# Attention plus mixture of experts on one core: another order of TensorE's work, routing moved between the first attention steps, first norm split over two engines

**Profile.** One profiled execution on the slowest core, in us unless ns is written; L12 is line 12 of the kernel. 1 busy time (PEld: TensorE's weight loads), 2 busy tenths in 40 slices (PEclk: granted clock), 3 DMA queues, 4 the chain that ended last, 5 costly groups with the idle time before them and its releaser, 6 DMA issues. The chain is left out here.

```text
span 741.3 us, 37473 instructions
## 1 busy us (share of the span) xinstructions
PE 594.9 (80%) x13771; PEld 489.6 (66%) x13772; DVE 588.0 (79%) x1243; ACT 500.9 (68%) x1014; POOL 403.6 (54%) x575
## 2 busy tenths in 40 slices
PE   0464068999999999999999876499999999999600
PEld 0242046777777777777777665389999999999500
DVE  3874975788898889888987885698888988898455
ACT  0474016687778778777876778289888988899500
POOL 5510053566666666666665664156666766667600
PEclk9876558999999999999999999799999999999955
DMA  8864135365556555655564547023333333323199
GB/s 247 339 185 144 41 108 163 113 182 144 164 157 185 153 149 161 178 142 161 168 179 128 164 117 203 2 64 86 86 86 90 85 85 86 87 81 85 47 351 325
DMA packets 158032, 106.01 MB, mean 143 GB/s; under 512 B 18098, under 2 KB 148538, under 8 KB 157980
## 3 DMA queue, kind: packets, MB, share of 16 engines
q1 hardware_dynamic: 140292, 82.79, 39.2%
q0 software_dynamic: 8640, 17.84, 7.4%
q10 hardware_dynamic: 9048, 4.66, 2.1%
HBM read 60.27 MB, written 44.71 MB: 142 GB/s over the span
## 5 line engine op out<-in xcount | busy, mean ns | idle before, releaser
L922 DVE TENSOR_REDUCE shift<-wide 128x4 f32<-128x1024 f32 (+1 forms) x192 | 194.4, 1042 | 41.5 <-PE wide L1110 41.2
L628 POOL DMA_INDIRECT parts_dram<-o_T,dest x142 | 149.6, 1054 | 80.7 <-DVE dest L1019 40.0
L681 ACT ACTIVATE probs<-wide 128x1024 f32<-128x1024 f32 x160 | 160.1, 1023 | 30.0 <-PE wide L1110 26.6
L583 POOL DMA_INDIRECT x_slots<-send,send_i x128 | 131.8, 1030 | 83.7 <-POOL send_i L578 37.0
L742 ACT ACTIVATE probs<-wide,b_all 128x256 f32<-128x256 f32 x284 | 117.7, 466 | 16.1 <-PE wide L1268 13.7
L1268 PE MATMUL wide<-lgT,xnT_all 128*128 128x256 f16 x852 | 106.3, 275 | 0.8 <-DVE lgT L1024 0.8
L1009 DVE TENSOR_TENSOR probs<-probs 128x512 f16<-128x512 f32 x142 | 98.4, 693 | 6.8 <-ACT probs L748 3.4
L1142 PE MATMUL wide<-max_k,max_q 32*64 32x192 f16 (+3 forms) x2048 | 74.0, 239 | 21.5 <-DVE packed_i L913 13.4
L1268 PEld LDWEIGHTS wide<-lgT,xnT_all 128*128 x852 | 81.2, 99 | 10.0 <-issue 1.2
L1158 PE MATMUL bank_head<-probs,v_pair 128*32 128x256 f32 (+3 forms) x2048 | 76.5, 301 | 2.8 <-ACT v_pair L713 2.8
L1158 PEld LDWEIGHTS bank_head<-probs,v_pair 128*32 128x32 f32 x2048 | 57.0, 110 | 27.0 <-issue 9.3
(11 more groups left out here) (163 smaller groups left out, 1079.7 us busy)
## 6 DMA issues: line engine op xcount, KB each, us to landing
qk_rows<-split SPq DMA_DIRECT2D x96, 128.0 KB
x_slots<-fill SPq DMA_DIRECT2D x16, 585.0 KB, 8.2
xg<-x_slots SPq DMA_DIRECT2D x71, 130.0 KB, 2.2
max_q<-qk_rows SPq DMA_DIRECT2D x32, 256.0 KB
max_k<-qk_rows SPq DMA_DIRECT2D x32, 256.0 KB
score_q<-qk_rows SPq DMA_DIRECT2D x32, 256.0 KB
score_k<-qk_rows SPq DMA_DIRECT2D x32, 256.0 KB
xn_all<-parts_dram SPq DMA_DIRECT2D x8, 1024.0 KB, 12.2
```

Source lines behind the costliest of these rows:

```text
L583: pool.indirect_dma_start(out=x_slots, out_offset=bass.IndirectOffsetOnAxis(ap=send_i[:, u, c:c + 1], axis=0), in_=send[:, u, c, :], in_of ...
L628: pool.indirect_dma_start(out=parts_dram, out_offset=bass.IndirectOffsetOnAxis(ap=dest[:, done, t:t + 1].bitcast(U32), axis=0), in_=y[:, p ...
L681: act.activation(probs[:, u, :], ps[:, :], ACT.Exp, scale=SCALE).then_inc(empty, 1)
L922: V.tensor_reduce(shift[:, par, :, gs[0]:gs[-1] + 1, blk], seen, axis=AX.X, op=ALU.max, negate=True).then_inc(empty, 1)
```

**Starting point.**

| what | before |
|---|---|
| measured, median of 3 | 747.43 us |
| the profiled execution's own time | 743.24 us |
| span of its profile | 741.3 us |
| TensorE matmul busy | 594.9 us (80%) |
| VectorE busy | 588.0 us (79%) |
| ScalarE busy | 500.9 us (68%) |
| GpSimd busy | 403.6 us (54%) |

**Reference program.**

```python
x  = target                                   # 32 x 256 x 128, f32
xn = layernorm(x)                             # no gain, no bias
qkv = xn @ w_qkv                              # 16 heads of 8
attn = softmax(causal(q @ k.T / sqrt(8))) @ v
a  = layernorm(attn @ w_proj + b_proj + xn) * gamma + beta
p  = softmax(xn @ Wr.T)                       # 8 experts
top 2 of p per token, weights as in p
f  = sum over the two: p_e * (gelu(xn @ W1[e] + b1[e]) @ W2[e] + b2[e])   # hidden 512
out = x + a + f
```

**Modification.** The order of USES and its banks are new; sending starts one step later; picks, counting and places come after steps 2 and 3, and packing at step 34. The first waits for the whole route become waits for parts of it. Batch 0's projection moves in among the norm's groups. The norm is written straight to its place, three tiles of four by VectorE and one by GpSimd, with one copy of the transposes in place of two. The filling of the slots goes from SyncE's queue (16 transfers) to ScalarE's (4). On GpSimd a step is now: first pair of writes, sums, second pair, and the last waits until the step's scores s1 are in their bank.

```diff
-        SEND = 3
+        SEND = 4
         USES = [
-            ("head", "o", FINISH), ("wide0", "s2", SOFT), ("wide1", "m2", MAXIMA),
-            ("wide2", "s3", SOFT), ("misc", "oT", FINISH), ("wide0", "m3", MAXIMA),
-            ("wide1", "s1", SOFT), ("head", "shift", SHIFT), ("wide2", "m1", MAXIMA),
-            ("misc", "onT", FINISH), ("wide0", "s4", SOFT), ("wide1", "m5", MAXIMA),
-            ("misc", "proj", FINISH), ("wide2", "s0", SOFT), ("head", "v", SOFT),
-            ("wide0", "m0", MAXIMA), ("wide1", "m4", MAXIMA), ("misc", "qk", PROJECT),
+            ("head", "o", FINISH), ("wide0", "s4", SOFT), ("wide1", "m3", MAXIMA),
+            ("head", "oT", FINISH), ("misc", "shift", SHIFT), ("wide2", "s3", SOFT),
+            ("wide0", "m0", MAXIMA), ("wide1", "s0", SOFT), ("wide2", "m5", MAXIMA),
+            ("misc", "onT", FINISH), ("wide0", "s2", SOFT), ("wide1", "m4", MAXIMA),
+            ("head", "v", SOFT), ("misc", "proj", FINISH), ("wide2", "s1", SOFT),
+            ("wide0", "m1", MAXIMA), ("wide1", "m2", MAXIMA), ("misc", "qk", PROJECT),
         ]
-        COPY_AFTER, SUM_AFTER, SEND_AFTER, ROWS_AFTER, LAST_AFTER = "onT", "s3", ("o", "shift"), ("v", "m0"), "m1"
+        COPY_AFTER, ROWS_AFTER, LAST_AFTER = "oT", "m2", "m0"
...
# GpSimd
+                pool.wait_ge(rstd_ready, c + 1)
+                for g in range(c * CG, (c + 1) * CG):
+                    t = 4 * g + 3
+                    pool.tensor_scalar(xn_all[:, t, :], x_all[:, t, :], mean[:, t:t + 1], rstd[:, t:t + 1], ALU.subtract, ALU.mult).then_inc(staged_too, 1)
...
             def send_tile(t, u, s):
...
+                if u == 1 and has(s, SOFT):
+                    full(pool, s, "s1")
...
-                for _, what, stage_ in USES:
-                    if what in SEND_AFTER and has(s, SEND):
-                        u = SEND_AFTER.index(what)
-                        send_tile(s * 2 + (u - 2 * SEND), u)
-                    if what == SUM_AFTER and has(s, FINISH):
-                        sums(s)
+                if has(s, SEND):
+                    send_tile(s * 2 - 2 * SEND, 0, s)
+                if has(s, FINISH):
+                    sums(s)
+                if has(s, SEND):
+                    send_tile(s * 2 + (1 - 2 * SEND), 1, s)
...
# ScalarE
             def group(g, q, b):
-                act.wait_ge(staged, g + 1)
-                act.activation(xn_all[:, bass.ds(g * 4, 4), :], stage[:, q % 2, :, :], ACT.Copy).then_inc(stage_copied, 1)
                 act.wait_ge(xnT_filled, g + 1)
-                act.activation(stage_T[:, q % 2, :], bank[("maxA", "maxB")[q % 2]][:, :], ACT.Copy).then_inc(xnT_ready, 1)
                 act.activation(xnT_all[:, bass.ds(g * (4 * P), 4 * P)], bank[("maxA", "maxB")[q % 2]][:, :], ACT.Copy).then_inc(xnT_ready, 1)
...
-                    if what in ROWS_AFTER and has(s + 1, SEND):
-                        u = ROWS_AFTER.index(what)
-                        copy_send(s * 2 + (u + 2 - 2 * SEND), u)
+                    if what == ROWS_AFTER and has(s + 1, SEND):
+                        for u in range(2):
+                            copy_send(s * 2 + (u + 2 - 2 * SEND), u)
...
-            steps(act, step, after=((exp_of_logits,),))
+            groups(act, group, step)
...
+            steps(act, step, after=((), (), (exp_of_logits,)))
...
# VectorE
             def step(s, par):
+                if isinstance(s, int) and s == B + MAXIMA:
+                    pack()
...
-            steps(dve, step, after=((picks,), (places,)))
+            steps(dve, step, after=((), (), (picks,), (places,)))
...
# TensorE
                             if isinstance(s, int) and s == MAXIMA:
-                                pe.wait_ge(route, ROUTE_DONE)
+                                pe.wait_ge(lgT_ready, GROUPS // 4)
+                                pe.wait_ge(logits_ready, GROUPS // 4)
+                                pe.wait_ge(xnT_ready, GROUPS)
+                            if isinstance(s, int) and s == SOFT:
+                                pe.wait_ge(route, ROUTE_COUNTED)
...
-            steps(pe, step, after=((), (count_picks,)))
+            for g in range(GROUPS):
+                group(g, g % 4, g // 4)
+                if g == 3:
+                    step(0, 0)
...
+            steps(pe, step, after=((), (), (), (count_picks,)))
```

More of the change, by code:

```diff
@@ L85, in attention_and_moe @@
         half = sb("half", [P, NT])
-        stage = sb("stage", [P, 2, 4, D])
-        stage_T = sb("stage_T", [P, 2, 4 * P])
         logits = sb("logits", [P, NT, E])
@@ L112, in attention_and_moe @@
         PIECES = E
-        piece = (stage[:, :, :, :].rearrange("p a b d -> p (a b d)"), stage_T[:, :, :].rearrange("p a q -> p (a q)"))
+        piece = [sb(f"piece{u}", [P, 2 * HID])[:, :] for u in range(2)]
         prob2, key, total, rank = (probs[:, u // 2, NT * E * (u % 2):NT * E * (u % 2 + 1)].rearrange("p (t e) -> p t e", e=E)
                                    for u in range(4))
-        past = probs[:, 2, 0:NS * E].rearrange("p (t e) -> p t e", e=E)
+        past = sb("past", [P, NS, E])
         pick = probs[:, 3, :].rearrange("p (c t e) -> p c t e", c=2, e=E)
@@ L182, in attention_and_moe @@
         staged = sem("staged")
-        stage_copied = sem("stage_copied")
+        staged_too = sem("staged_too")
         xnT_filled = sem("xnT_filled")
@@ L321, in beyond, with steps @@
             return s > n if isinstance(s, int) else True
-        def steps(eng, step, after=((), ())):
+        def steps(eng, step, after=()):
             first_whole = STAGES
             count = (B - 1 - first_whole) // 2 * 2
-            for s in range(first_whole):
+            for s in range(1, first_whole):
                 step(s, s % 2)
@@ L380, in attention_and_moe, with groups @@
         GROUPS = NT // 4
+        CG = GROUPS // CHUNKS
         ROUTE_PICKED = 18
         CONSTS = 36
-        ROUTE_DONE = 57
-        def groups(eng, body):
+        ROUTE_COUNTED, ROUTE_PLACED, ROUTE_PACKED = 34, 41, 57
+        def groups(eng, body, step):
             for q in range(4):
                 body(q, q, 0)
+            step(0, 0)
             with eng.Fori(1, GROUPS // 4) as b:
@@ L400, in _ @@
                 sp.dma_start(x_all[:, c * TC:(c + 1) * TC, :], xt[:, c * TC:(c + 1) * TC, :]).then_inc(x_loaded[c], 16)
[L402 to L405, removed]
             with nc.allow_non_contiguous_dma(reason="biases by hidden unit, once"):
@@ L412, in load_piece @@
                 sp.dma_start(piece[i % 2].rearrange("p (a b) -> p a b", b=w.shape[2]), w).then_inc(piece_loaded[i % 2], 16)
-            sp.wait_ge(logits_filled, GROUPS // 4)
-            for i in range(2):
-                load_piece(i)
             sp.wait_ge(edges_ready, 1)
@@ L479, in step @@
                     sp.dma_start(fields(2, SLOT // 2 - 1), split[:, 1, :, :]).then_inc(rows_stored, 16)
+            step(0, 0)
+            for i in range(2):
+                load_piece(i)
             steps(sp, step)
@@ L567, in _, with send_tile @@
                     pool.wait_ge(pairs_cleared, 3)
-            pool.wait_ge(stage_copied, GROUPS)
-            def send_tile(t, u):
+            pool.wait_ge(staged, GROUPS)
+            pool.wait_ge(staged_too, GROUPS)
+            def send_tile(t, u, s):
                 later(pool, sent[u], (t - u) * 16, beyond(t, 1))
@@ L598, in step @@
                 if isinstance(s, int) and s == SEND:
-                    pool.wait_ge(slots_filled, 256)
-                    pool.wait_ge(route, ROUTE_DONE)
-                for _, what, stage_ in USES:
-                    if what in SEND_AFTER and has(s, SEND):
-                        u = SEND_AFTER.index(what)
-                        send_tile(s * 2 + (u - 2 * SEND), u)
-                    if what == SUM_AFTER and has(s, FINISH):
-                        sums(s)
+                    pool.wait_ge(slots_filled, 64)
+                    pool.wait_ge(route, ROUTE_PLACED)
+                if has(s, SEND):
[4 more added lines that the diff above has]
+                    send_tile(s * 2 + (1 - 2 * SEND), 1, s)
                 if has(s, FINISH):
@@ L617, in _ @@
             steps(pool, step)
+            pool.wait_ge(route, ROUTE_PACKED)
             def tile(s, k, experts):
@@ L644, in _ @@
             act.activation(wrT[:, 0:E], bank["head"][:, 0:E], ACT.Copy).then_inc(wrT_ready, 1)
+            act.wait_ge(fill_ready, 1)
+            xs = x_slots.rearrange("(c p r) d -> p c (r d)", c=16, p=P)
+            for c in range(0, 16, 4):
+                act.dma_start(xs[:, c:c + 4, :], fill[:, :, :].rearrange("p r (o d) -> p o (r d)", o=1).to_broadcast([P, 4, SLOT_ROWS // P // 16 * SW])).then_inc(slots_filled, 16)
             def rows_of_logits(b):
                 act.wait_ge(lgT_filled, b + 1)
-                act.activation(lgT[:, :], bank["misc"][:, :], ACT.Copy).then_inc(lgT_ready, 1)
+                act.activation(lgT[:, :], wide[0][:, 0:4 * P], ACT.Copy).then_inc(lgT_ready, 1)
```

(66 more changed lines are left out.)

**Outcome.** Change in run time: +5.1%.

The kernel with the change took 786.02 us (median of 10 runs, 781.47 to 787.58), the kernel before 747.50 us (10 runs, 742.14 to 751.03): ratio 1.0513, 95% interval 1.0478 to 1.0547. It is 38.5 us slower. The profiled execution took 783.61 us, its span is 781.9 us.

What follows compares the result with a forecast made beforehand. It took VectorE's router chain to hold TensorE back before attention, and TensorE itself to bound the steady period. Terms: 747.4 - 16.5 (front) - 4 (steps) + 2 (end) = 729 us; predicted 728, 8 times in 10 between 716 and 739.

Steps and rivals of the forecast that it cites:

- The strongest way to the other side: Steady steps: scores and maxima stall on banks 0.8 us in each of 28 steps; with 4 us end loss, about 757 us.
- The order's term: Steady steps: four small-to-full-size matmul changes, not six, save up to 0.3 us; counted 0.15 us over 28 steps, 4 us gained.
- The front's gain: Before attention: about 8 us earlier start, about 4 from batch 0's projection and low parts, 4.4 of packing; 16 to 17 us.
- The end: Last steps: sends finish one step later and packing's 4.4 us sits near them; 2 us lost, expert stage unchanged.

**Why the prediction was wrong.**

The prediction said 728 us (its terms add up to 729), with 716 to 739 as its range; the kernel took 786.02 us.

**The main cause was left out of the sum.** GpSimd's second pair of writes now waits until the step's last scores are in their bank. The prediction does not mention that wait, so it stood in the sum at nothing; GpSimd, busy for 54% of the span before, looked far from the bound. With this one wait taken out the kernel took 744.79 us, and with the wait kept but a second buffer for the rows 744.04 us: it is worth 41 to 42 us, more than the whole 38.5 us loss. That alone does not bring the time into the range, so other terms were off too, as told below. The mechanism is a closed loop, whose links in one step of the changed kernel are:

| link | us |
|---|---|
| start of the second pair of writes (305.56) to ScalarE's second row copy, which needs that buffer back (309.29) | 3.73 |
| to the copy of the values' sums, behind it in ScalarE's queue (310.09) | 0.80 |
| to TensorE's transposes of those sums (310.82) | 0.73 |
| TensorE's order from there to the last part of the step's last scores (316.44) | 5.62 |
| to the start of the next second pair (317.49) | 1.05 |
| sum: the length of a step | 11.93 |

The kernel before took 10.66 us a step, the changed one without the gate 10.86. An engine off the bound came onto the path because its completion frees a buffer that a busier engine fills, and that engine works its queue in order. ScalarE waited 3.1 us for an unrelated transfer, and the sums were copied 1.4 us after their matmuls had ended (308.69 to 310.09); TensorE lost 1.1 us a step waiting for that copy. The Trainium skill, "Perfetto Trace Analysis", section "Tensor Engine Instruction (MATMUL, LD_WEIGHTS)", says that ScalarE, VectorE and GpSimd are strictly first in, first out; the trace agrees: a projection whose matmuls had ended by 306.38 us was copied by ScalarE only at 309.62, behind the row copy that waited until 309.29. The gate's place matters as the loop says: on scores that are ready 2.1 us earlier it cost nothing (746.63 us against 744.79). In the old order, where the loop is 11.00 us in one step of the trace, a gate on its late scores made the kernel before take 762.11 us.

**The strongest way to the other side was named wrongly.** It was to be stalls of the dense run of scores and maxima, 0.8 us a step. They exist, but are 0.5 us and not the cause: they stay, at 0.52 us for the fifth maxima, in the run without the gate that took 744.79 us.

**The order's term had the right parts and the wrong sign.** Predicted were up to 0.3 us a step saved by fewer changes from small to full-size matmuls, less some wait for a bank: 4 us gained. Measured with the gate out of both, the new order took 744.79 us and the old one 736.90 us: 7.9 us lost. TensorE's work fell by about 0.27 us a step, close to what was counted; its idle time rose by 0.47. The mis-sized part is the wait in front of the fifth maxima, which follow the third scores in the same bank with two parts between, and wait for an exponential of 1.02 us: 0.52 us a step with the new order, nearly nothing with the old. The Trainium skill, "TensorEngine Tiling (Array Packing)", section "Key Properties", says that changing the tiling mode drains TensorE; the trace of the kernel before is in line with it: scores of one shape gave way to full-size transposes after 0.58 us and to maxima of their own tile size after 0.39. The Trainium skill, "Trainium Kernel Development and Optimization", section "Performance Expectations", warns that matmul busy time is a bad metric for how close a kernel is to the roofline, since matmuls are pipelined; here the order with more busy time (79.31 of 80 us against 75.88) was the faster one.

**The front's gain was sized too large.** Predicted were 16 to 17 us, from maxima that start near 54 us. They started at 61.40 us, and the first copy of the sums came 9.8 us earlier (11.9 us earlier, at 111.73 us, without the gate and with the old order). VectorE's queue has batch 0's low parts ahead of the second chunk's norm, and stood there 5.19 us for ScalarE's high parts. With that one operation moved behind the third chunk's norm, in the kernel without the gate and with the old order, the first maxima started at 56.31 us, the first copy of the sums came 18.8 us earlier than in the kernel before (104.87 against 123.62), and the time fell from 736.90 to 731.14 us. The prediction had seen that batch 0's projection moves in among the groups, and took its new place as free.

**The end was undersized, mostly through the gate.** Predicted were 2 us lost. The last six steps took 15.7 us more than before; without the gate they took 6.1 us more (76.55 against 70.47), and with the old order as well 3.6 us more (74.10). Each of these figures is from one execution.

So of the new parts, the front is a gain, the order a small loss and the gate a large one. What is not separated is the price of packing late from that of sending a step later, and the start of attention is not explained: from the first to the fourth copy of the sums it was 35.75 us before and 39.27 after, and 35.15 to 40.29 in the runs on the changed kernel.

**What to carry to other kernels.**

Before giving an idle engine a wait, follow what its result frees: who refills that buffer, what stands behind the refill in that engine's queue, and whether it leads back to the event waited for. Add up that loop; here it cost nothing while it was shorter than the step and set the step when it was longer, and a second buffer opened it as well as taking out the wait did. The same holds for work moved forward: an operation that waits in the middle of an in-order queue holds back everything behind it, as batch 0's low parts held back the norm by 5.19 us.

**What the runs showed of the hardware that was not expected.**

The GpSimd share of the first norm, the same operation on a tile of 128x128, took 0.79 us against VectorE's 0.34. An indirect write of 128 rows of 520 bytes from the second pair, whose issue took 0.97 us on GpSimd, had its buffer free for ScalarE only 2.4 us after that issue began (306.86 to 309.29), so the instruction's own row shows less than half of what a waiting engine pays.
